# Whole rows gathered by the attention scores, stored, and loaded back by the messages

### Which function is being tuned?

```python
h = (x @ W.T).reshape(n, H, D)
alpha = einsum('ehd,hd->eh', h[src], a_src) + einsum('ehd,hd->eh', h[dst], a_dst)
enc = relu(edge_attr @ edge_W.T + edge_b).reshape(-1, H, D)
alpha = alpha + sum(enc * h[dst], axis=-1)
alpha = where(alpha >= 0, alpha, 0.2 * alpha)
ex = exp(alpha - segment_max(alpha, dst)[dst])
out = segment_sum(h[src] * (ex / denom[dst])[..., None], dst)
```

### What does the change do?

- `tablea` becomes a table of wide rows: 256 features and the H products, 1056 or 1040 bytes. SP stores both parts into it; `table` isn't written in these layers any more.
- The scores gather such whole rows into a buffer `rows` in `bufa`, behind `HB`. VectorE reads the H products from the end of the row. SP waits for the four gathers of a group and stores their features to a DRAM tensor `passed`, in the order of the list (`pass_rows`, 512 KB for each group, pieces of 1024 bytes). A gather of group g waits, on POOL, also for the store of group g-4.
- The messages gather nothing. SP loads each group's 512 KB from `passed` (4096 bytes on a partition), as soon as group g-4 is consumed.

```diff
-    m.tablea = {h: nc.dram_tensor(f"tablea{h}", (NODES, h), ...) for h in (4, 8)}
+    m.tablea = {h: nc.dram_tensor(f"tablea{h}", (NODES, D + h), ...) for h in (4, 8)}
+    m.passed = nc.dram_tensor("passed", (NT // EG, P, EG * D), F32, kind="Internal").ap()
...
 def pool_gathers(...)
             pool.wait_ge(free, g * unit + unit)
+            if stored and g >= RING:
+                pool.wait_ge(stored[g % RING], g // RING * 16)
...
+def pass_rows(sp, m, rows, gathered, stored):
+    for g in range(NT // EG):
+        sp.wait_ge(gathered[g % RING], (g // RING + 1) * (16 * EG))
+        sp.dma_start(m.passed[g].rearrange("p (k w) -> p k w", w=D), rows[:, ring(g % RING), 0:D]
+                     ).then_inc(stored[g % RING], 16)
+    for q in range(RING):
+        sp.wait_ge(stored[q], 16 * (NT // RT))
...
 def gat, sync
-                sp.dma_start(m.table.rearrange("(t p) w -> p t w", p=B), hb3[:, :, 0:D])
+                sp.dma_start(rowsa[:, :, 0:D], hb3[:, :, 0:D]).then_inc(tables, 16)
...
-                sp.dma_start(m.tablea[H].rearrange("(t p) w -> p t w", p=B), t3(asrc))
+                sp.dma_start(rowsa[:, :, D:W], t3(asrc)).then_inc(tables, 16)
...
 def edge_scores and edge_sums
+        rows = Arena(m.bufa[:, NBLK * W:]).take(P, [RT, W])
+                pass_rows(sp, m, rows, gathered, stored)
-                pool_gathers(pool, m, "dst", scored, 1, m.tablea[H], lambda k: asg[:, k, :], gathered)
+                pool_gathers(pool, m, "dst", scored, 1, m.tablea[H], lambda k: rows[:, k, :], gathered, stored)
-                        v.scalar_tensor_tensor(sums[:, j, :], asg[:, j, :], ...
+                        v.scalar_tensor_tensor(sums[:, j, :], rows[:, j, D:W], ...
...
 def edge_messages
-            @block.gpsimd
-            def _(pool):
-                pool_gathers(pool, m, "dst", msg_ready, 1, m.table, lambda k: rows[:, k, :], gathered)
+            @block.sync
+            def _(sp):
+                for g in range(NT // EG):
+                    sp.wait_ge(msg_ready, g + 1)
+                    sp.dma_start(rows[:, ring(g % RING), :], m.passed[g].rearrange("p (k w) -> p k w", w=D)
+                                 ).then_inc(loaded[g % RING], 16)
...
-                    v.wait_ge(gathered[g], i * (16 * EG) + 16 * EG)
+                    v.wait_ge(loaded[g], i * 16 + 16)
```

More of the change, by code:

```diff
@@ L160, in build @@
     m.table2 = nc.dram_tensor("table2", (NODES, HID), F32, kind="Internal").ap()
-    m.tablea = {h: nc.dram_tensor(f"tablea{h}", (NODES, h), F32, kind="Internal").ap() for h in (4, 8)}
+    m.tablea = {h: nc.dram_tensor(f"tablea{h}", (NODES, D + h), F32, kind="Internal").ap() for h in (4, 8)}
+    m.passed = nc.dram_tensor("passed", (NT // EG, P, EG * D), F32, kind="Internal").ap()
     m.tokens = nc.dram_tensor("tokens", (SPARE + NODES, D), F32, kind="Internal").ap()
@@ L627, in fields, with pool_gathers @@
     return m.lists[key][:, :].rearrange("p (c f) -> p c f", f=PF)
-def pool_gathers(pool, m, key, free, unit, table, rows, gathered):
+def pool_gathers(pool, m, key, free, unit, table, rows, gathered, stored=None):
     lst = fields(m, key)
@@ L2097, in _ @@
             def _(sp):
-                sp.dma_start(m.table.rearrange("(t p) w -> p t w", p=B), hb3[:, :, 0:D]).then_inc(tables, 16)
+                rowsa = m.tablea[H].rearrange("(t p) w -> p t w", p=B)
+                sp.dma_start(rowsa[:, :, 0:D], hb3[:, :, 0:D]).then_inc(tables, 16)
                 if l == 2:
@@ L2102, in _ @@
                 sp.wait_ge(ready, 1)
-                sp.dma_start(m.tablea[H].rearrange("(t p) w -> p t w", p=B), t3(asrc)).then_inc(tables, 16)
+                sp.dma_start(rowsa[:, :, D:W], t3(asrc)).then_inc(tables, 16)
                 sp.wait_ge(tables, 48 if l == 2 else 32)
@@ L2160, in edge_scores @@
         space = Arena(m.bufb[:, NT * 8:])
-        sums, part, asg = (space.take(P, [RT, H]) for _ in range(3))
+        sums, part = (space.take(P, [RT, H]) for _ in range(2))
+        rows = Arena(m.bufa[:, NBLK * W:]).take(P, [RT, W])
         onehot, onehotT = space.take(P, [RT, B], BF16), space.take(B, [RT, P])
@@ L2172, in edge_scores @@
         w_in, made, steps, scored = sem("w_in"), sem("made"), sem("steps"), sem("scored")
-        gathered = [sem(f"gathered{g}") for g in range(RING)]
+        gathered, stored = ([sem(f"{n}{g}") for g in range(RING)] for n in ("gathered", "stored"))
         with nc.Block() as block:
@@ L2207, in combine @@
                         v.tensor_tensor(enc[:, q, :], enc[:, q, :], tgt[:, 0:D], ALU.mult)
-                        v.scalar_tensor_tensor(sums[:, j, :], asg[:, j, :], lst[:, ds(i * RT + j, 1), 6],
+                        v.scalar_tensor_tensor(sums[:, j, :], rows[:, j, D:W], lst[:, ds(i * RT + j, 1), 6],
                                                tgt[:, D:W], ALU.add, ALU.add).then_inc(combined, 1)
@@ L2289, in edge_sums @@
         space = Arena(m.bufb[:, NT * 8:])
-        sums, asg = space.take(P, [RT, H]), space.take(P, [RT, H])
+        sums = space.take(P, [RT, H])
+        rows = Arena(m.bufa[:, NBLK * W:]).take(P, [RT, W])
         onehot, onehotT = space.take(P, [RT, B], BF16), space.take(B, [RT, P])
@@ L2316, in combine @@
                     for j in range(g * EG, (g + 1) * EG):
-                        o = v.scalar_tensor_tensor(sums[:, j, :], asg[:, j, :], lst[:, ds(i * RT + j, 1), 6],
+                        o = v.scalar_tensor_tensor(sums[:, j, :], rows[:, j, D:W], lst[:, ds(i * RT + j, 1), 6],
                                                    pw[g % 2][:, j % EG * H:(j % EG + 1) * H], ALU.add, ALU.add)
@@ L2564, in edge_messages, with _ @@
             sem(n) for n in ("hot_ready", "msg_ready", "summed", "taken", "free"))
-        gathered = [sem(f"gathered{g}") for g in range(RING)]
+        loaded = [sem(f"loaded{g}") for g in range(RING)]
         bank = lambda b: ps[:B, b % NBANK * 512:b % NBANK * 512 + W]
         with nc.Block() as block:
-            @block.gpsimd
-            def _(pool):
-                pool_gathers(pool, m, "dst", msg_ready, 1, m.table, lambda k: rows[:, k, :], gathered)
+            @block.sync
+            def _(sp):
+                for g in range(NT // EG):
+                    sp.wait_ge(msg_ready, g + 1)
+                    sp.dma_start(rows[:, ring(g % RING), :], m.passed[g].rearrange("p (k w) -> p k w", w=D)
+                                 ).then_inc(loaded[g % RING], 16)
             @block.vector
```

### What did one profiled run look like?

The page is one execution under the profiler, slowest core; times in us unless marked ns, Lnnn a source line. Parts: engine busy times, 40 slices in busy tenths (PEclk is TensorE's granted clock), DMA queues, the critical chain, the costliest instruction groups (busy, mean ns, idle before and its releaser), DMA issues. The chain is left out here.

```text
span 9444.0 us, 79926 instructions
## 1 busy us (share of the span) xinstructions
PE 5019.2 (53%) x17334; PEld 3463.3 (37%) x17335; DVE 3012.9 (32%) x8688; ACT 1820.9 (19%) x4291; POOL 5492.1 (58%) x5318
## 2 busy tenths in 40 slices
PE   0010562663725666576463839845669945246454
PEld 0010342442414553233342634423447744233344
DVE  6840002004035551001002037864441143244501
ACT  0000331331100002334331213320013311100011
POOL 0776776776775765575675736747720047567322
PEclk9999776775866777898676969977669955567577
DMA  1101332331313440673332630003310000023144
GB/s 51 42 3 28 105 105 45 105 105 13 109 35 124 131 115 9 185 210 98 100 105 59 203 92 3 3 6 101 100 34 13 7 16 2 1 86 100 47 162 139
DMA packets 383247, 708.00 MB, mean 75 GB/s; under 512 B 145814, under 2 KB 235484, under 8 KB 379895
## 3 DMA queue, kind: packets, MB, share of 16 engines
q0 software_dynamic: 250624, 477.16, 19.5%
q1 hardware_dynamic: 132343, 227.59, 7.1%
HBM read 618.69 MB, written 84.54 MB: 74 GB/s over the span
## 5 line engine op out<-in xcount | busy, mean ns | idle before, releaser
L760 PE MATMUL ps<-bufb 128*125 128x257 f32 (+2 forms) x3328 | 1350.7, 567 | 1407.4 <-ACT bufb L654 712.9
L637 POOL DMA_INDIRECT bufb<-table,list_dst x1248 | 1275.2, 1022 | 548.3 <-issue 360.7
L760 PEld LDWEIGHTS ps<-bufb 128*125 128x125 f32 x3328 | 794.1, 250 | 1963.0 <-issue 1835.1
L637 POOL DMA_INDIRECT bufb<-tablea,list_dst x832 | 796.5, 957 | 1120.9 <-DVEq L2307 732.9
L637 POOL DMA_INDIRECT bufa<-table,list_dst x832 | 842.0, 1012 | 413.7 <-issue 252.8
L2607 PE MATMUL ps<-list_src,bufa 128*125 128x264 f32 x1664 | 665.0, 567 | 592.4 <-DVE bufa L661 457.0
L637 POOL DMA_INDIRECT bufb<-table,list_src x832 | 786.7, 946 | 319.0 <-issue 244.9
L2607 PEld LDWEIGHTS ps<-list_src,bufa 128*125 128x125 f32 x1664 | 435.7, 274 | 820.9 <-issue 718.5
L242 POOL DMA_INDIRECT edges_src<-bufb,slots x400 | 500.6, 1251 | 363.4 <-ACTq L336 221.5
L242 POOL DMA_INDIRECT edges_dst<-list_dst,slots x400 | 545.7, 1364 | 217.5 <-issue 131.7
L290 POOL DMA_INDIRECT edges_sorted<-list_dst,slots x416 | 398.6, 958 | 306.7 <-issue 129.9
(11 more groups left out here) (455 smaller groups left out, 8603.5 us busy)
## 6 DMA issues: line engine op xcount, KB each, us to landing
bufb<-in_L_ffn_W SPq DMA_DIRECT2D x128, 512.0 KB, 4.5
bufa<-lows SPq DMA_DIRECT2D x52, 512.0 KB, 4.1
bufb<-table,list_dst POOLq DMA_INDIRECT x1248, 3.5
bufb<-in_L_ffn_W SPq DMA_DIRECT2D x16, 1024.0 KB, 8.4
bufb<-tokens SPq DMA_DIRECT2D x64, 256.0 KB, 2.9
answers<-bufb SPq DMA_DIRECT2D x64, 256.0 KB
bufb<-table,list_src POOLq DMA_INDIRECT x832, 2.7
bufb<-tablea,list_dst POOLq DMA_INDIRECT x832, 2.3
```

What stands on the lines that cost most here:

```text
L637: pool.indirect_dma_start(out=rows(t % RT), out_offset=None, in_=table, in_offset=bass.IndirectOffsetOnAxis(ap=lst[:, t, 0:1].bitcast(I32) ...
L760: pe.matmul(ps[:B, ds(banks.at[j], W)], onehot[:, j, :], rows[:, j, :], start=False, stop=False, skip_group_check=True).then_inc(summed, 1)
```

### What were the times without the change?

| | us |
|---|---|
| median of 3 runs | 9442.88 (9435.45 to 9447.5) |
| the profiled execution's own time | 9445.73 |
| its span | 9444.0 |
| scores of layer 2, layer 3 | 587, 527 |
| messages of layer 2, layer 3 | 557, 561 |
| POOL busy | 5492.1 (58% of the span) |
| PE busy | 5019.2 (53%) |
| DVE busy | 3012.9 (32%) |

### What was predicted before the run?

POOL's gathers were taken to bound both message stages and layer 3's scores, but not layer 2's scores. Messages -542, clock +15 and scores +10 sum to -517 us, giving 8926 us; range 8840 to 9160.

### What happened to the run time?

Run time went down by 4.4%.

The changed kernel takes **9030.45 us** (median of 8 runs, 9011.31 to 9045.13), the kernel before 9446.41 us on the same chip (8 runs, 9435.45 to 9461.31): ratio 0.9557, 95% interval 0.9545 to 0.9568. It is faster by 416 us, where I had summed 517 and predicted 8926. The time lies inside the range (8840 to 9160), but above my forecast's own 8870 to 9010: some 100 us of the gain are missing. The profiled execution took 9038.52 us with a span of 9036.7.

The account below looks back on a forecast made before the run.

Parts of the forecast that it names:

- main term: Both message stages: without gathers they take 286 and 290 us instead of 557 and 561, together -542 us.
- Rival C: Messages: loads are served one at a time, 4.1 us each, 430 us a stage; total 9195; chance 6%.
- Rival B: Messages: PE stays at 1.2 GHz, 3.9 us a group, 411 us a stage; total 9157; chance 10%.
- The messages' loop: Messages: DVE and PE wait for each other in a loop closing every two groups, 5.40 us, 2.70 a group.
- 103 x 2.70: Layer 2's messages: 103 groups at the loop's 2.70 us each, the main part of the stage's 286 us.
- The clock: Messages: PE's granted clock 0.97, with 6% of groups at the lower level, 1.2 us more each: +15 us.
- +10: Scores of both layers: wider gathers and added stores cost only later landings at the end, +10 us.
- rival D: Scores: gathers slow down beside the stores, +133 us over both layers; total 9049; chance 8%.
- E: Scores: reads and DRAM writes hamper each other, POOL stands at the stores; slower than before, 9778; chance 4%.
- Layer 3's scores: Layer 3's scores: POOL's gathers bind them at 527 us; +4 to +8 for the last store, about 532.
- The tables' stores: SP's stores of the tables: as many and as large, in another place; 0, give or take 5 us.
- Rival A: Messages: PE's sequencer passes the wait early, so 2.32 us a group, 78 us less; total 8848; chance 8%.

Follow-up runs that it names:

- banks20: The changed kernel with each round's bank list padded from 18 to 20 numbers, so every list starts at a multiple of 16 bytes: 8970.60 us, ratio 0.9469.
- best kernel: The changed kernel with aligned bank lists, layer 2's block-number load moved behind the encodings, and even groups' register load ahead of the waits: 8817.41 us, ratio 0.9332.
- banks20_off: The changed kernel with bank lists padded to 20 numbers a round, but each starting 8 bytes behind a multiple of 16: 9120.57 us, ratio 0.9626.
- ahead: The changed kernel with PE's register load of an even group in the messages placed before the waits instead of behind them: 9004.63 us, ratio 0.9522.

### Why was the prediction right or wrong?

**The bound and the main term held.** The messages lost 488 us of the forecast 527. POOL's gathers were all that bound the messages. With them gone DVE waits for PE, and the loads land in 3.8 us (median) with four slots ahead. Rival C fell: the copy waits 1.1 us for loads. Rival B fell: the clock is 0.92, not 0.5.

**The messages' loop was right and the sum of them wrong.** Forecast for a pair of groups 5.40 us, measured 5.22: the handover is 0.04 instead of 0.10 us, and the next copy starts 0.78 us after the one-hots' start and not 0.95. The step that failed is "103 x 2.70": I took the loop from two groups in the middle of a round and multiplied it by 103, without asking what PE's sequencer does at the head of a round. The load stood in the trace of before, up to 3.8 us long, and I never read it, because nothing waited for it there. It cost 36 and 32 us (banks20): for each of the 13 long loads of a layer a wait of 1.9 us, 24 us in all, and the rest at the lower clock. With these 68 us the forecast would have been 8994.

**The clock** was to be 0.97; it is 0.92, and 0.98 in banks20. So for a stage without the stall the figure was nearly right, but not its price: the +15 spread the lower level over 6% of all groups, while in banks20 only the first two groups of layer 2's messages were slow (their 16 records took 6.17 us, all later ones 3.82), which is 2.4 us and not 7. The Trainium skill ("TensorE: Matmul & The Clock Gate", What's actually happening) calls the low clock the default, which activity lifts; these rows agree, with 0.98 where the loop has no long gap and 0.92 where one of 3.2 us comes back every eight groups.

**The scores of layer 2** are the second failed step: "+10", with bounds of 0 and +133 that I built only from POOL's gathers and the transfer engines. The measured +64 lies inside these bounds for another reason. The gathers did not lengthen (400.15 / 416 = 0.962 us before, 400.78 / 416 = 0.963 after), so rival D is dead, and so is E: POOL stood at the stores for 1.2 us in 4 times. (D's price of +133 rests in part on 576 us for layer 2, which the prediction gives without a row.) By the Trainium skill ("SBUF — State Buffer", Who interferes with whom) the stores were to add nothing to the gathers, and the trace agrees with its 0.963. What the stores did hamper was the register load of PE's sequencer, at the head of each group of a stage that PE bounds. I had named PE as that stage's bound, and then costed only what the change does to POOL. It was also luck that the whole time fell inside 8840 to 9160: the upper end was there for rivals D and B, and neither took place.

**Layer 3's scores** came as forecast, 532 us, with a transfer share of 0.71 at 205 GB/s; POOL still bounds that stage, with DVE 355 us behind its gathers (357 before). **The tables' stores** were to be 0, give or take 5: the stage of layer 2 starts 9 us later, and of these only the 3.5 in the wait of its first DVE instruction can be theirs (12.34 us before, 15.81 after); the small columns now go into wide rows. The other 5.7 us were there before the first of these stores, which is issued at 5624.3 instead of 5618.6, in stages that the change leaves alone. In layer 3 the store of the small columns is issued over 11.98 us instead of 9.48, and the stretch from layer 2's messages to layer 3's scores takes 722 us instead of 721.

**Rival A** missed in its reason (the sequencer does not pass the wait early), but its pace of 2.32 us a group is what the best kernel reaches (its pairs take 4.35 and 5.01 us by turns, and not 4.64; that both give 2.32 is chance), once the code has the load ahead of the wait and the long loads are gone.

### What carries over to other kernels?

When a change removes the bound of a stage, list what the next engine's **sequencer** does as well: register loads, at the head of a round too and not only of a group. They are in no row of busy time, and a slow bound hides them at no cost. Put them ahead of waits or behind queued work, start register lists at multiples of 16 bytes (8 bytes off one was slow here; other offsets were not tried), and where a transfer is added beside a stage, ask what it does to every engine that takes something from SBUF there, above all to the one that sets the stage's pace.

### What did the runs show of the hardware that I had not expected?

- A load of 16 registers from SBUF took 1.10 us with each list at a multiple of 16 bytes and 3.81 us with each 8 bytes further (104 loads each in banks20 and banks20_off); one of 4 registers 0.33 us, one of 1 register 0.30.
- Stores of 512 KB from SBUF beside it lengthened the load of 4 registers to up to 1.17 us (mean 0.56 in layer 2's scores, 0.77 in layer 3's); gathers of whole rows did not (0.330 to 0.343 us). Beside transfers of 512 KB into SBUF the loads of 1 and of 16 registers kept their times.
- Two edits that took 68 and 8 us off the two message stages alone took off 118 together. In the rows of ahead a gap of 3.77 us is followed by matmuls at the clock's lower level, so that a stall left in the loop takes back what is gained around it.
